# Query products behind the second pair of key-score products, in a fused attention and FFN layer

### Which function is being tuned?

```python
xn = _layernorm(x, axis=-1)
# attention
q = (xn @ Wq.T).reshape(b, t, 8, 64)
kv_latent = xn @ Wkv_down.T                       # 64 wide
k = (kv_latent @ Wk_up.T).reshape(b, t, 8, 64)
v = (kv_latent @ Wv_up.T).reshape(b, t, 8, 64)
attn = softmax(einsum('bqhd,bkhd->bhqk', q, k) * 64 ** -0.5)
att = einsum('bhqk,bkhd->bqhd', attn, v).reshape(b, t, 512) @ Wo.T
# feed-forward; fp4_linear quantizes both operands in blocks of 16
h = silu(fp4_linear(xn, w_gate)) * fp4_linear(xn, w_up)
ffn = fp4_linear(h, w_down)
return x + att + ffn
```

### What was edited?

In the slots that make queries, TensorE runs the second pair of key-score products ahead of the query products instead of behind them, and ScalarE runs the second exponential ahead of the copy of the queries. In the other slots nothing changes.

```diff
@@ scalar, slot(t)
                 exp(0)
+                exp(1)
                 m = q_pair(t)
                 if m is not None:
...
                     act.activation(qp_hi[:, :], m1[:, :], ACT.Copy).then_inc(q_hi_done, 1)
-                exp(1)
                 exp(2)
                 exp(3)
@@ tensor, slot(t)
                 key_scores(t, 0)
+                key_scores(t, 1)
                 if q_pair(t) is not None:
 
                     if t.within(SLOTS):
                         pe.wait_ge(silu_done, t.n(1, 1))
...
                     limbs(m1[:, :], [(wqk_hi[:, k, cols], wqk_lo[:, k, cols], xt_hi[:, b, k, :], xt_lo[:, b, k, :])
                                      for k in range(KD)]).then_inc(q_psum, 1)
-                key_scores(t, 1)
                 d = down_chunk(t)
```

### What did one profiled run look like?

How to read it: one execution, slowest core, us unless ns; L and a number is a source line. 1 busy time by engine, 2 the same in 40 slices (tenths; PEclk the granted TensorE clock), 3 DMA queues, 4 the chain that set the end, 5 groups by cost and what they waited for, 6 DMA issues and landing times.

```text
span 1474.5 us, 25492 instructions
## 1 busy us (share of the span) xinstructions
PE 1379.2 (94%) x7910; PEld 1022.5 (69%) x7910; DVE 1175.9 (80%) x2472; ACT 713.6 (48%) x1574; POOL 1212.0 (82%) x1336
## 2 busy tenths in 40 slices
PE   1479999999999999999999999999999999999996
PEld 0356677776867777686777677676867777686775
DVE  7677878888888888878888888888788888876662
ACT  3445545545454544545454554545454554545441
POOL 7648888889888888988888898888888888987773
PEclk9689999999999999999999999999999999999998
DMA  4031232122223222222222123222222322222220
GB/s 127 0 79 49 64 87 69 54 74 72 69 61 81 69 65 63 73 78 55 78 73 72 52 73 83 62 66 73 71 54 72 84 65 62 66 69 55 55 58 29
DMA packets 73557, 98.07 MB, mean 67 GB/s; under 512 B 12752, under 2 KB 40144, under 8 KB 73424
## 3 DMA queue, kind: packets, MB, share of 16 engines
q1 hardware_dynamic: 73424, 96.45, 24.8%
HBM read 37.16 MB, written 8.65 MB: 31 GB/s over the span
## 4 chain that ended last, share of the span: by engine, by line
PE 60%; POOL 21%; DVE 10%; issue 5%; ACT 2%; DMA 1%; POOLq 0%; SPq 0%; ACTq 0%; DVEq 0%
PE m L871 29%; PE po L1032 10%; POOL key_sum L518 10%; PE mx L971 5%; PE st L999 5%; PE st L1000 4%; PE m L1046 2%; POOL h_norm L537 2%; POOL h_norm L535 2%; DVE inv_den L794 2%; POOL hq L483 2%; PE m L983 1%; DVE row_max L723 1%; DVE xn L819 1%; POOL h_norm L483 1%
## 5 line engine op out<-in xcount | busy, mean ns | idle before, releaser
L608 ACT ACTIVATE probs<-st 128x512 f32<-128x512 f32 x512 | 284.2, 594 | 321.8 <-PE st L1000 321.8
L518 POOL TENSOR_TENSOR key_sum<-key_sum,probs 128x512 f32<-128x512 f32 x256 | 328.8, 1284 | 36.7
L723 DVE TENSOR_REDUCE row_max<-mx 128x1 f32<-128x512 f32 x512 | 322.7, 671 | 1.2 <-PE mx L971 0.6
L1032 PE MATMUL po<-probs,lat_tok 128*64 128x512 f32 x1024 | 233.8, 599 | 0.0
L999 PE MATMUL st<-q_hi,lat 128*128 128x512 f32 x512 | 217.0, 424 | 0.7 <-ACT probs L608 0.5
L1000 PE MATMUL st<-q_lo,lat 65*128 65x512 f32 x512 | 202.6, 396 | 0.0
L971 PE MATMUL mx<-lat,q_hi 128*128 128x512 f32 x512 | 175.5, 417 | 11.3 <-DMA q_hi<-qp_hi 5.3
L616 ACT ACTIVATE hid<-m 128x352 f32<-128x352 f32 x128 | 59.4, 464 | 245.5 <-PE m L871 245.5
L871 PE MATMUL m<-wgu_hi,xt_hi 128*128 128x352 f32 x512 | 168.4, 329 | 4.1 <-DVE lat L830 0.8
L871 PE MATMUL m<-wgu_hi,xt_lo 128*128 128x352 f32 x512 | 165.8, 324 | 0.0
L871 PE MATMUL m<-wgu_lo,xt_hi 128*128 128x352 f32 x512 | 165.7, 324 | 0.0
(11 more groups left out here) (179 smaller groups left out, 3329.3 us busy)
## 6 DMA issues: line engine op xcount, KB each, us to landing
q_hi<-qp_hi SPq DMA_DIRECT2D x256, 128.0 KB, 2.3
q_lo<-qp_lo SPq DMA_DIRECT2D x128, 128.0 KB, 2.4
inv_b<-inv_rows SPq DMA_DIRECT2D x128, 128.0 KB, 2.9
x_in<-in_L_attn_x_dram SPq DMA_DIRECT2D x64, 128.0 KB, 2.3
acc<-in_L_attn_x_dram SPq DMA_DIRECT2D x64, 128.0 KB, 2.1
out_dram<-acc SPq DMA_DIRECT2D x32, 256.0 KB, 2.6
q_lo<-neg_max SPq DMA_DIRECT2D x128, 2.0 KB
inv_rows<-inv_den SPq DMA_DIRECT2D x64, 4.0 KB
```

The costliest lines, as they stand in the source:

```text
L518: pool.tensor_tensor(total, first, last, ALU.add).then_inc(sum_step, 1)
L608: act.activation(probs[:, t.c % 2, kc, :], st[kc % 2][:, :], ACT.Exp).then_inc(exp_done, 1)
L723: dve.tensor_reduce(row_max[:, u.c % 2, qc:qc + 1], mx[qc % 2][:, :], AX.X, ALU.max).then_inc(mx_taken, 1)
L1032: last = pe.matmul(po[v * R:(v + 1) * R, :], lat_tok[:, s.c % 2, kc, 0:R], probs[:, v, kc, :], start=(kc == 0), stop=(kc == CH - 1))
```

### How fast was the old version?

| what | value |
|---|---|
| median of 3 runs | 1476.88 us (1475.17 to 1479.99) |
| span of the profiled execution | 1474.5 us |
| TensorE busy | 1379.2 us, 94% |
| GpSimd busy | 1212.0 us, 82% |
| VectorE busy | 1175.9 us, 80% |
| ScalarE busy | 713.6 us, 48% |
| chain that ended last | PE 60%, POOL 21%, DVE 10%, issue 5% |
| mean granted TensorE clock | 0.985 |

### Faster or slower?

New time over old: 1.0038, so close to no change.

The kernel with the change takes 1483.33 us (median of 4 runs, 1480.67 to 1483.73) against 1477.39 us before on the same chip: a ratio of 1.0038, 95% interval 1.0024 to 1.0053. It is slower by 5.9 us. The profiled execution has a span of 1481.7 us, 7.2 us more than before.

The account below looks back on a forecast made before the run. TensorE was taken to bound the kernel where the change acts. Losses of 0.47, 0.4 and 0.5 us less gains of 0.2 and 0.2 us, over 16 sequences, gave 16 us; half counted, 8 us: 1485 us, range 1477 to 1494.

Parts of the forecast that it names:

- The copy moves back by 0.47 us, and the chain behind it has too little slack for that.: ScalarE's query copy, ahead of the q_hi DMAs, moves 0.47 us back; slack before the next slot's product: none to 0.26 us.
- The bank waits of 0.20 us, twice in eight slots, go, and come back as waits for the DMA.: Query products' waits for VectorE's bank, 30 times, 6.1 us in the whole, vanish but return as waits for the DMA.
- Losses of 0.47, 0.4 and 0.5 us (slots 1, 5 and 7).: TensorE's stalls per sequence at next-slot query-score products; with gains of 0.2 and 0.2 us, net 1.0 us.
- Half is taken up by the other engines.: VectorE and GpSimd bound part of each round and take up some stalls; half of 16 us counted, 8 us.
- The exponential that comes earlier helps nobody.: ScalarE's second exponential comes 0.47 us earlier without gain, because the third key products wait for the first exponential.
- the strongest counter-argument: TensorE's later waits absorb the stalls while the 6.1 us of bank waits go, giving 1472 us; no separate chance given.

### Why was the prediction right, and where a term of it was off?

- **The main cause.** The change is 5.9 us slower (1483.33 against 1477.39 us) because ScalarE's copy of the queries starts 0.47 us later (3.48 instead of 3.01 us after the transposition of the row maxima in its slot), so that the second of the two DMAs that place the queries is issued 0.46 to 0.49 us later, and TensorE's first query-score product of the next slot stands waiting for it. Its idle time for that DMA grew from 5.3 to 23.2 us. With ScalarE's reordering alone the kernel took 1486.77 us against 1475.64 us, 11.1 us slower; with TensorE's reordering alone 1473.96 us, 1.7 us faster. When the query-score products read queries that had long been in place, so that they had no recent DMA to wait for, the change made the kernel 4.0 us faster (1469.26 against 1473.31 us).
- **The copy moves back by 0.47 us, and the chain behind it has too little slack for that.** Right: 0.47 us was measured in all four query-making slots of a sequence, and the waits appeared behind three of them (slots 5, 7 and 1 of its eight), none behind the fourth (slot 3), as forecast. The slack was misjudged in one place. The forecast had none in slot 1, 0.26 us in slot 5 and something between in slot 7. In 12 sequences of the kernel before, the DMA landed 6.47 us after the transposition (median), and a product that waited for it started at 6.51 us. In slots 5 and 7 the product started at 6.80 us (median), so there was 0.29 us of slack; in slot 1 it waited in only 4 of 12 rounds and had 0.14 to 0.23 us of slack in the other eight. The one round of slot 1 that the forecast read was among the four. After the change the DMA landed at 6.95 us and the product stood waiting in all 36 of these slots, to start at 7.00 us. Against the kernel before it came 0.36 us later in slot 1, 0.20 us in slot 5 and 0.13 us in slot 7 (means; 0.20 us in slot 7 without two rounds whose DMA was late), where 0.47, 0.2 and 0.3 us net were forecast.
- **What a wait for a DMA is made of.** In the trace of after the copy starts at 703.74 us, the first of two issues takes 0.49 us, and the second DMA lands 2.30 us behind its own issue, for 128 KB. The median of these DMAs was 2.3 us in both kernels, so one that is issued later lands later by as much. The Trainium skill, "DMA: Bandwidth & Descriptors", section on the anatomy of one DMA, puts a fixed cost of about 2.0 us, whatever the size, on a transfer that GpSimd issues. The 2.30 us here, for a transfer that SyncE issues, is of that size; these runs have no other size of this transfer to separate the parts.
- **The bank waits of 0.20 us, twice in eight slots, go, and come back as waits for the DMA.** The mechanism was right and the size was not. This is the term that was mis-sized: 0.4 us of gain in a sequence was forecast, and 1.13 us was measured, as the time by which the first query-score product of the next slot is ready earlier. Three slots gained (0.44 us in slot 5, 0.45 in slot 7, 0.24 in slot 1), not two; in slot 1 most of the idle times ahead of the query products were 0.07 to 0.12 us, and the list of waits counts none under 0.15 us. Before, the query products started 0.94 us after the transposition where they waited for the bank and 0.58 us where they did not: 0.36 us lost, though the trace shows 0.20 us of idle time, for the previous product is drawn as busy for 0.40 us although the next can start 0.23 us after it. And the first product behind a wait is followed by the second after 0.34 us instead of 0.23.
- **Losses of 0.47, 0.4 and 0.5 us (slots 1, 5 and 7).** Undersized for the same reason, if the loss is counted as the growth of the wait, since TensorE comes earlier to the wait by what it gained: 0.64 us in slot 5, 0.58 in slot 7, 0.60 in slot 1, 1.82 us in all against 1.37 forecast. The two errors have opposite signs; the net was 0.69 us in a sequence, 11 us in all, where 1.0 and 16 us were forecast.
- **Half is taken up by the other engines.** Near: of 0.69 us a sequence kept 0.40. TensorE's waits for GpSimd's key sums fell from 5.2 to 1.0 us, and rose to 9.4 us in the kernel that ran faster (TensorE's reordering alone). Slack of this kind works both ways: it cut the loss of the change, and it took part of the gain of its good half, of which 1.7 us were left.
- **The exponential that comes earlier helps nobody.** Right: with ScalarE's reordering alone nothing became faster. There the second exponential stands behind key products that come after the query products, which held the copy back to 3.60 us in two of the slots instead of 3.48. A sequence took 86.05 us against 85.87 us with the whole change, 2.9 us over 16. That is part of why it lost 11.1 us and not 5.9; what made the rest no run settles.
- **Why the strongest counter-argument failed.** It had all stalls taken up by later waits while the bank waits go, ending at 1472 us. The gain it counted on exists, but the wait for the DMA stands behind it in each of these rounds and ate it: after the transposition the products were ready at 6.35 us and started at 7.0.
- **What the forecast of the total owed to chance.** 1485 us was forecast and 1483.33 measured. The net delay in a sequence was forecast too large, 1.0 us against 0.69 us, and the share of it that stays was forecast at a half and was 0.40 of 0.69 us, so 8 us were forecast where the rounds show 6.4 us. Part of the measured time is no effect of the change at all: in the profiled pair 2.1 of 7.2 us were there before the first slot in which the programs differ, in a stretch where the granted clock was 0.63 (78 to 91 us) and 1.00 in the kernel before. That was in no term of the forecast.

### What stays open

The clock at the end of the lead adds to the scatter of the times. From 78 to 91 us the mean granted clock was 0.63 in the profiled execution of the kernel after and 0.68 with ScalarE's reordering alone, against 1.00 before and 0.97 with TensorE's reordering alone. All four run the same instructions up to slot 1, which begins later than that, so the reorderings are not what lowered it; what did, no run here shows. Of the four runs after, the one with a mean granted clock of 0.986 took 1480.67 us and those at 0.981 to 0.984 took 1483.19 to 1483.73 us; the kernel before has a like spread, with 1478.98 us at 0.983 and 1474.51 us at 0.986. So how much of the 5.9 us between the medians is such scatter isn't known to better than the interval of the ratio, 1.0024 to 1.0053 (3.5 to 7.8 us); the regular rounds show a loss without it (0.40 us in each of 16).

Whether the waits themselves bring on a lower clock later was not tried. With ScalarE's reordering alone the clock was 0.97 from 106 to 231 us; after the whole change it was 1.00.

### What carries over to other kernels?

An engine that is 48% busy can still hold the most urgent job: a short copy that feeds a DMA with over 2 us to landing goes ahead of everything on its engine that nobody waits for. Follow the copy through issue and landing to the instruction that reads it, and compare that with when the reader would be ready, in every kind of round and in several rounds of each. Here the slack was 0.29 us in two places and 0.23 us at most in the third, less than the 0.47 us by which the copy moved, so all three turned into waits. And a change of order on two engines is two changes: one of these halves gained, the other lost, and only runs of each alone tell them apart.

### What did the runs show that was not expected?

- A stall of TensorE costs more than the idle time ahead of the matmul. Products of 512 columns came every 0.23 us but are drawn 0.40 us long, and idle time is counted from the drawn end, which leaves 0.17 us of a stall out; a wait of 0.20 us on the page was 0.36 us between starts and 0.47 us with the slower second product. The Trainium skill, "TensorE: Matmul & The Clock Gate", section on single matmul latency, gives (398 + N) / 2.4 ns at the full clock for a single bf16 product of N columns, which is 379 ns for 512. The 0.39 to 0.40 us of this trace are within a tenth of it, but the ends of products are modelled in the trace, so this is no measurement of it. Its section on the back-to-back gap gives N / 2.4 + 2.5 for an isolated gap, 216 ns, and about 131 ns a product for a sustained stream; the 0.23 us here is within a tenth of the first and does not agree with the second.
- The idle time of the weight loads shows such stalls better. With ScalarE's reordering alone the list has 48 waits of the weight loads for the DMA and only 23 of PE; the other 25 idle times of PE were 0.03 to 0.10 us, too short for the list.
- Two executions can differ by 2 us before their programs do. In the profiled execution of the kernel after, the six query products from 87.45 us ran at the lower level of 1.2 GHz and started 0.43 us apart behind the first, not 0.23, though nothing ahead of them had been changed.
